# Output projection node by node with 512 moving columns, its first four weight tiles turned in the last attention step

### What is the reference?

```python
h = relu(layernorm(x))
# layer 0: q, k, v, each through two 1024x1024 products; 16 heads; a mask scattered from 6144 edges
out = softmax(q2 @ k2.T * scale + mask) @ v2
x = x + out @ wo.T + bo                      # the output projection
h = relu(layernorm(x))
# layer 1: u = h @ root + bias + sum over 8 relations of (mean over its edges of h) @ weight[r]
#          x = x + tanh(u) * z + h * (1 - z), z = [u, h] @ w_gate + b_gate
# layers 2 and 3: a mean-aggregating layer of two products each, a sparse product
```

### Which lines change?

The result of the projection is now made as rows: the activations of 128 nodes are stationary and 512 columns of the turned `wo` move, first for output columns 0 to 511 of the three node tiles, then for columns 512 to 1023. All eight turned tiles of `wo` are kept (four in the ring, four in new tiles `wo_t`). None is turned in the value projection, four in the last step of attention, four between the products. The bias is added to x by VectorE as a row; the result is not turned and not evicted by ScalarE, VectorE adds it to x from PSUM. The norm of a node tile runs when that tile's second half is added. The load of root blocks 4 to 7 stands ahead of the wait for the count scatters.

```diff
@@ loads
             load(T_WO, rows(wo), 1)
+            sp_.dma_start(brow[:, :], bo.partition_broadcast(P)).then_inc(S["brow_in"], 16)
...
             load(T_ROOT, rows(root), 1)
+            load(T_ROOT + RING, lambda i: root[bass.ds((i + RING) * P, P), :], 1)
             landed(sp_, counts_added, EC)
...
             relation_counts(0)
             relation_counts(1)
             weight_rows(0)
             weight_rows(1)
-            load(T_ROOT + RING, lambda i: root[bass.ds((i + RING) * P, P), :], 1)
@@ TensorE, value projection
-                    if KT - 3 <= j < KT - 1:
-                        turn_weight(g + 1, j + 3 - KT)
@@ TensorE, attention
+                if o + 1 == H:
+                    turn_output(0)
+                    turn_output(1)
                 if pair:
                     weigh_values(e - 1)
                 turn_probs(e, 2)
...
                 if o + 1 < H:
                     scores(pair + 1, 2)
+                else:
+                    turn_output(2)
                 turn_probs(o, 1)
                 turn_probs(o, 2)
+                if o + 1 == H:
+                    turn_output(3)
                 weigh_values(e)
@@ TensorE, output projection
-            for j in range(KT):
-                if j + 2 < KT:
-                    turn_weight(6, j + 2)
-                need(pe, S["y_evacuated"], j - 1)
-                column_tile(6, j, 0, None if j else pair_ready)
-                if j:
-                    turn_y(j - 1)
-            turn_y(KT - 1)
+            def output_blocks(f, nt, blocks):
+                for k in blocks:
+                    if f == 0 and nt == 0 and k >= KT - 2:
+                        pe.wait_ge(S["last_lo"], k - (KT - 3))
+                    for a, w in ((0, 0), (0, 1), (1, 0)):
+                        weight = (whi_all, wlo_all)[w] if f == 0 else wo_t[w]
+                        mm = pe.matmul(ps[:, NT * f + nt, :].rearrange("p (j o) -> p j o", j=RING),
+                                       acts[:, 0, a, k, P * nt:P * nt + P], weight[:, :, k, :],
+                                       start=k == 0 and a == w, stop=k == KT - 1 and a == 1, skip_group_check=True)
...
             pe.wait_ge(S["pair_lo"], KT - 2)
+            pe.wait_ge(S["w_lo"], T_WO + RING)
+            output_blocks(0, 0, range(KT - 2))
+            turn_output(4)
+            output_blocks(0, 1, range(KT - 2))
+            turn_output(5)
+            turn_output(6)
+            output_blocks(0, 2, range(KT - 2))
+            turn_output(7)
+            for nt in range(NT):
+                output_blocks(0, nt, range(KT - 2, KT))
...
+            pe.wait_ge(S["w_lo"], T_WO + KT)
+            output_blocks(1, 0, range(KT))
+            output_blocks(1, 1, range(KT))
+            first_tile(0)
+            output_blocks(1, 2, range(KT - 2))
+            first_tile(1)
+            output_blocks(1, 2, range(KT - 2, KT))
@@ ScalarE
-                act.activation(y_t[:, j % 2, :], ps[:, j % 2, 0:N], ACT.Identity,
-                               bias=bcol[:, T_WO + j:T_WO + j + 1]).then_inc(S["y_evacuated"], 1)
+            for j in range(RING, KT):
+                column_high(j)
+            for s in range(RING):
+                row_high_at(T_ROOT + s, T_WO + RING + W_CREDIT)
@@ VectorE
+            column_low(4)
             dve.wait_ge(S["x_in"], 16)
+            dve.wait_ge(S["brow_in"], 16)
+            for nt in range(NT):
+                add_bo(nt)
+            for j in range(RING + 1, KT):
+                column_low(j)
+            dve.wait_ge(S["x_biased"], NT)
+            for nt in range(NT):
+                add_y(0, nt)
+            for nt in range(NT):
+                y_stats(0, nt)
+            low_at(T_ROOT)
+            low_at(T_ROOT + 1)
+            add_y(1, 0)
+            y_stats(1, 0)
...
             var_of(1, 0)
+            low_at(T_ROOT + 2)
             norm_shift(1, 0)
+            low_at(T_ROOT + 3)
+            add_y(1, 1)
+            y_stats(1, 1)
             var_of(1, 1)
+            norm_shift(1, 1)
+            tile_turned_low(Y_H1, 0)
+            tile_turned_low(Y_H1 + 1, 1)
+            add_y(1, 2)
+            y_stats(1, 2)
             var_of(1, 2)
```

More of the change, by code:

```diff
@@ L88, in build @@
         brow = sb("brow", [P, D], F32)
-        bcol = sb("bcol", [P, 7 * KT], F32)
-        b_in = sb("b_in", [7 * KT, P], F32)
+        bcol = sb("bcol", [P, 6 * KT], F32)
+        b_in = sb("b_in", [6 * KT, P], F32)
         stats = sb("stats", [P, NT, 2, 6], F32)
@@ L98, in build @@
         raw = [sb(f"raw{i}", [P, D], F32) for i in range(RING)]
-        whi = [sb(f"whi{i}", [P, KT, P], F32R) for i in range(RING)]
-        wlo = [sb(f"wlo{i}", [P, KT, P], F32R) for i in range(RING)]
+        whi_all = sb("whi_all", [P, RING, KT, P], F32R)
+        wlo_all = sb("wlo_all", [P, RING, KT, P], F32R)
+        whi = [whi_all[:, i, :, :] for i in range(RING)]
+        wlo = [wlo_all[:, i, :, :] for i in range(RING)]
         wt = [xres[:, i, :] for i in range(2)]
@@ L136, in build @@
         sc = [sc_x[:, i, :, :] for i in range(2)] + [sc_more[:, i, :, :] for i in range(2)]
-        y_t = brow[:, 0:2 * N].rearrange("p (b n) -> p b n", b=2)
         with ExitStack() as scope:
-            h = sb("h", [P, NT, D], F32, scope)
+            sb("place_0", [P, 2, KT, N], F32R, scope)
+            wo_t = [sb(f"wo_t_{s}", [P, RING, KT, P], F32R, scope) for s in ("hi", "lo")]
+        with ExitStack() as scope:
+            u = sb("u", [P, NT, D], F32, scope)
             h_row = [sb(f"h_row_{s}", [P, NT, D], F32R, scope) for s in ("hi", "lo")]
-            h_t = [sb(f"h_t_{s}", [P, KT, N], F32R, scope) for s in ("hi", "lo")]
             mean_f = sb("mean_f", [P, 2, N], F32, scope)
@@ L147, in build @@
             inv = sb("inv", [P, N], F32, scope)
-            u = sb("u", [P, NT, D], F32, scope)
             w3 = [sb(f"w3_{s}", [P, NT, N], F32R, scope) for s in ("hi", "lo")]
+            h = sb("h", [P, NT, D], F32, scope)
+            h_t = [sb(f"h_t_{s}", [P, KT, N], F32R, scope) for s in ("hi", "lo")]
         tanh_u = rows_b[:, :, :].rearrange("p r c -> p (r c)").rearrange("p (t d) -> p t d", t=NT)
@@ L178, in build @@
             probs_turned pt_hi pt_lo pv_done spread_made spread_read pair_made pair_hi pair_lo last_lo
-            y_evacuated y_turned y_added
+            y_made y_added x_biased
             row_hi row_lo agg_ready agg_read mean_hi mean_lo
@@ L195, in build @@
         T_WO = 6 * KT
+        WO_BANK = (0, 2, 0, 2, 4, 6, 4, 6)
         T_ROOT = 7 * KT
@@ L437, in turn_tile, with turn_output @@
                 mm.then_inc(S["turned"], 1)
[L439 to L444, removed]
+            def turn_output(j):
+                pe.wait_ge(raw_in[j % RING], use_of_slot(6, j))
+                if j == 0:
+                    pe.wait_ge(S["scores_read"], H * NT)
+                if j in (2, 3):
+                    pe.wait_ge(S["w_lo"], T_WO + j - 1)
+                if j == 4:
+                    pe.wait_ge(S["pt_lo"], H * NT)
+                if j == 5:
+                    pe.wait_ge(S["pair_made"], H // 2)
+                    pe.wait_ge(S["spread_read"], H // 2)
+                if j > 5:
+                    pe.wait_ge(S["w_lo"], T_WO + j - 1)
                 for k in range(KT):
-                    mm = pe.transpose(ps[:, 4 - 2 * (j % 2) + k // 4, P * (k % 4):P * (k % 4) + P],
+                    mm = pe.transpose(ps[:, WO_BANK[j] + k // 4, P * (k % 4):P * (k % 4) + P],
                                       raw[j % RING][:, P * k:P * k + P], ident[:, :])
@@ L472, in _ @@
                 mm.then_inc(S["start_turned"], 1)
-            pe.wait_ge(S["bcol_in"], 16 * 7)
+            pe.wait_ge(S["bcol_in"], 16 * 6)
             pe.wait_ge(S["start_lo"], 1)
-            pe.transpose(ps[:, 2, 0:7 * KT], b_in[:, :], ident[0:7 * KT, 0:7 * KT]).then_inc(S["bcol_made"], 1)
+            pe.transpose(ps[:, 2, 0:6 * KT], b_in[:, :], ident[0:6 * KT, 0:6 * KT]).then_inc(S["bcol_made"], 1)
             pe.wait_ge(S["edge_cols"], 1)
@@ L507, in scores @@
                     pe.wait_ge(S["scores_read"], 4)
-                elif nt < 2:
-                    pe.wait_ge(S["w_lo"], T_WO + 1 + nt)
-                else:
+                elif nt == NT - 1:
                     pe.wait_ge(S["scores_read"], 2)
@@ L607, in _ @@
                     scores(pair + 1, 2)
+                else:
+                    turn_output(2)
                 turn_probs(o, 1)
                 turn_probs(o, 2)
+                if o + 1 == H:
+                    turn_output(3)
                 weigh_values(e)
             weigh_values(H - 1)
-            pe.wait_ge(S["scores_read"], H * NT)
-            pe.wait_ge(S["pair_lo"], KT - 2)
-            def pair_ready(k):
-                if k >= KT - 2:
-                    pe.wait_ge(S["last_lo"], k - (KT - 3))
@@ L635, in _ @@
-            turn_y(KT - 1)
+            def output_blocks(f, nt, blocks):
[7 more added lines that the diff above has]
```

(114 more changed lines are left out.)

### What does the profiler show before the change?

The page is one execution under the profiler, slowest core; times in us unless marked ns, Lnnn a source line. Parts: engine busy times, 40 slices in busy tenths (PEclk is TensorE's granted clock), DMA queues, the critical chain, the costliest instruction groups (busy, mean ns, idle before and its releaser), DMA issues.

```text
span 954.3 us, 13653 instructions
## 1 busy us (share of the span) xinstructions
PE 925.5 (97%) x4723; PEld 814.2 (85%) x4723; DVE 604.3 (63%) x998; ACT 368.5 (39%) x580; POOL 482.6 (51%) x431
## 2 busy tenths in 40 slices
PE   5999999998999978999999999999999999999998
PEld 4999999997889956888888888888888887887886
DVE  6989888876884433646566565656656656433645
ACT  6433333346884334223232332322224335323432
POOL 5443444555564543557576765757675700320363
PEclk9999999999999989999999999999999999999999
DMA  7998866561336336354444445453343443333412
GB/s 202 256 265 231 213 161 158 140 152 6 46 51 193 68 76 238 114 129 147 149 107 146 110 154 156 114 160 97 88 112 114 139 150 131 131 100 99 133 45 89
DMA packets 89795, 128.08 MB, mean 134 GB/s; under 512 B 34488, under 2 KB 67472, under 8 KB 89744
## 3 DMA queue, kind: packets, MB, share of 16 engines
q1 hardware_dynamic: 72640, 123.02, 42.7%
q0 software_dynamic: 15584, 0.11, 4.2%
q10 hardware_dynamic: 1520, 4.30, 1.3%
HBM read 116.65 MB, written 7.59 MB: 130 GB/s over the span
## 4 chain that ended last, share of the span: by engine, by line
PE 84%; DMA 7%; POOL 4%; issue 2%; DVE 2%; ACT 1%; SPq 0%; POOLq 0%; ACTq 0%
PE ps L643 46%; PE ps L458 21%; PE ps L717 8%; DMA count_d<-met,cell 4%; PE ps L586 2%; PE ps L528 2%; PE ps L515 2%; POOL count_d L1769 1%; DMA weight_d<-weight_sum,cell 1%; DMA raw<-in_L_gnn_root 1%; DMA b_in<-in_L_gnn_bo 1%; DVE wlo L1351 1%; PE ps L427 1%; POOL weight_d L1820 1%; PE ps L852 1%
## 5 line engine op out<-in xcount | busy, mean ns | idle before, releaser
L1351 DVE TENSOR_TENSOR wlo<-raw,whi 128x1024 fp32r<-128x1024 f32 x120 | 196.7, 1648 | 124.0 <-ACT whi L931 123.8
L458 PE MATMUL ps<-acts,whi 128*128 128x384 f32 (+1 forms) x896 | 230.8, 338 | 0.0
L458 PEld LDWEIGHTS ps<-acts,whi 128*128 128x128 f32 x896 | 162.7, 190 | 0.9 <-issue 0.8
L458 PE MATMUL ps<-acts,wlo 128*128 128x384 f32 (+1 forms) x448 | 150.7, 336 | 0.0
L1799 POOL TENSOR_TENSOR mean_lo<-mean_f,mean_hi 128x384 fp32r<-128x384 f32 x76 | 88.6, 1165 | 122.1 <-ACT mean_hi L1087 122.0
L1087 ACT ACTIVATE mean_hi<-mean_f 128x384 fp32r<-128x384 f32 x76 | 39.9, 525 | 275.5 <-DVE mean_f L1496 275.5
L643 PE MATMUL ps<-whi,mean_hi 128*128 128x512 f32 x452 | 141.0, 393 | 0.2 <-POOL mean_lo L1799 0.2
L643 PE MATMUL ps<-whi,mean_lo 128*128 128x512 f32 x452 | 140.1, 391 | 0.0
L643 PE MATMUL ps<-wlo,mean_hi 128*128 128x512 f32 x452 | 140.0, 391 | 0.0
L931 ACT ACTIVATE whi<-raw 128x1024 fp32r<-128x1024 f32 x120 | 124.9, 1049 | 23.5 <-PE ps L643 18.0
L1820 POOL DMA_INDIRECT weight_d<-weight_sum,cell x48 | 94.6, 1970 | 30.7 <-DMA weight_d<-weight_sum,cell 21.6
(11 more groups left out here) (200 smaller groups left out, 1508.2 us busy)
## 6 DMA issues: line engine op xcount, KB each, us to landing
raw<-in_L_gnn_weight SPq DMA_DIRECT2D x64, 512.0 KB, 3.4
rows_b<-rows_d SPq DMA_DIRECT2D x24, 384.0 KB, 5.3
raw<-in_L_gnn_w_gate SPq DMA_DIRECT2D x16, 512.0 KB, 3.4
raw<-in_L_gnn_W_self SPq DMA_DIRECT2D x16, 512.0 KB, 3.7
raw<-in_L_gnn_W_neigh SPq DMA_DIRECT2D x16, 512.0 KB, 3.9
count_d<-total_r SPq DMA_DIRECT2D x8, 576.0 KB, 5.2
rel_r<-count_d SPq DMA_DIRECT2D x8, 576.0 KB, 4.7
raw<-in_L_gnn_wq SPq DMA_DIRECT2D x32, 128.0 KB, 6.1
```

The source lines that it names most:

```text
L458: mm = pe.matmul(ps[:, j % 2, 0:N], stationary[j % RING][:, k, :], acts[:, a, moving, k, :], start=i == 0, stop=i == 3 * KT - 1)
L1351: dve.tensor_tensor(wlo_row[slot], raw[slot][:, :], whi_row[slot].bitcast(F32), ALU.subtract)\
```

### How long did it take before?

| | |
|---|---|
| time, median of 3 | 953.47 us (952.38 to 955.92) |
| profiled execution, its own time | 956.02 us |
| its span | 954.3 us |
| TensorE busy | 925.5 us (97%) |
| VectorE, ScalarE, GpSimd busy | 604.3, 368.5, 482.6 us |
| mean granted TensorE clock | 0.995 |
| chain that ended last | TensorE 84%, DMA 7%, GpSimd 4%, issue 2%, VectorE 2%, ScalarE 1% |

### What was predicted before the run?

TensorE was taken as the bound, with two pauses behind the projection. Relation 0 would start at 365.4 instead of 382.50 us, 17 us sooner; less 1 or 2 us of waiting, about 16 are kept: 937.5 us, range 933.5 to 944.

### What happened to the run time?

New time over old: 0.983, so faster.

| | before | after |
|---|---|---|
| time, median of 4 | 953.83 us | 937.66 us (936.63 to 939.28) |
| ratio to before, 95% interval | | 0.983 (0.9807 to 0.9854) |
| profiled execution, its own time | 956.02 us | 938.04 us |
| its span | 954.3 us | 936.3 us |
| TensorE busy | 925.5 us (97%) | 916.2 us (98%) |

The account below looks back on a forecast made before the run.

Parts of the forecast that it names:

- both pauses: Behind the output projection: root product waits for the norm of all eight column tiles; root blocks 4 to 7 wait for weights.
- The column work does not shrink, the turns of the result go: Output projection: eight units stay about 33 us either way; the eight turns of the result, 3.1 us, go.
- The projection starts at 297.5 us: Output projection start: 295.1 - 1.7 (value projection turns) + 3.5 (last attention step turns) + 0.6 (waiting), about 297.5 us.
- The extra waiting: Last attention step: the four added turns bring about 0.6 us of waiting on ScalarE and VectorE.
- The root product follows without a pause: After the projection ends at 334.0 us: norm of nodes 0 and 1 runs under node 2's products; root product ends 365.4.
- Relation 0 waits 1 or 2 us for its weights or means, because the count scatters do not move: Relation 0 start: scatters still end at 351 to 353 us, counts and first weights land some 10 us later; wait 1 or 2.
- The forecast wait: At relation 0: TensorE should wait 1 or 2 us for its weights or means, behind the count scatters.
- All of it is kept, and nothing is gained behind: Behind relation 0's start: the about 16 us left are all kept, since TensorE is busy without a break there.

### Why was the prediction right, and what it missed?

The forecast was 937.5 us and 937.66 us were measured. The mechanism held: both pauses went. Two waits, ahead of the projection and at relation 0, were forecast wrongly with little effect on the sum, and the closeness of the number is partly luck. The main cause of the gain is that TensorE no longer pauses between the output projection and relation 0, and it takes two edits together: the new projection, with the norm running under its last products, and the root weights loaded ahead of the wait for the count scatters. With that load moved alone the old kernel saved 2.5 us (ratio 0.9974); with all of the change but that load 6.1 us (0.9936); with both 16.2 us (0.983), 7.6 us more than the two apart (each of the three is known to 1 to 2.4 us either way). (The 6.1 us hold 1 to 2 us of faster relation products, see the last point of the list.) Without the earlier load TensorE came 11.46 us too soon to weights that had not landed.

- **The column work does not shrink, the turns of the result go.** Right. The projection took 37.29 us; 36.5 were forecast, and about 0.9 more are two turns of normed rows that now stand inside it (0.44 us each).
- **The projection starts at 297.5 us**, four turns into the last attention step, two out of the value projection, 0.6 us of waiting. It started at 297.66, but this is luck. The extra waiting did not come: TensorE's idle gap in the last attention step was 0.34 us, and 0.53 before. In its place the profile of the changed kernel has a stretch of half clock early in attention (mean clock 0.89 between 225 and 240 us, 1.00 before). In two other runs, the same program up to there and at full clock (1.00), the projection started 1.4 to 1.5 us sooner, at 296.1 and 296.3 us. So at the clock of before the start was forecast more than 1 us too late.
- **The root product follows without a pause.** Right: it started at 334.95 us (334.0 forecast), 7.8 us sooner than before. With the norm held back until the projection was done, relation 0 started 9.3 us later and the kernel saved 8.4 us instead of 16.2. So the early norm is worth 7.8 us; the earlier load, measured likewise by taking it back alone, is worth 10.1 (16.2 - 6.1). Part of both is the clock: in the stretch between projection and relation 0 it was 0.89 of the full 2.4 GHz before and 1.00 after. The Trainium skill, TensorE: Matmul & The Clock Gate, "What's actually happening", tells of such a gate with a half and a full rate that goes by how busy the engine is. The traces agree: with the load put back behind the scatters TensorE idled for 11.46 us, the granted clock was 0.50 in the first 3.7 us of the products behind, and 18 products took 6.50 us instead of 4.12.
- **Relation 0 waits 1 or 2 us for its weights or means, because the count scatters do not move.** This step failed in what is waited for. TensorE waited 0.64 us for the planes of counts, and these waited not for the scatters, over at 350.1 us, but for GpSimd's split of the normed rows (355.51 to 363.10), ahead of them on its engine. With that split moved ahead the wait for planes was gone (but VectorE was held up, and the kernel saved only 11.1 us). The forecast wait can be real: the scatters ended between 347.7 and 357.8 us in the eight traces, and where they ended at 354.0, with two tiles of `wo` turned in the value projection, TensorE waited 4.75 us for relation 0's counts and means. So two chains end within a few microseconds of TensorE, and the forecast saw one.
- **All of it is kept, and nothing is gained behind.** Kept, yes. But the relations ran 1.7 us faster (18 products of 512 columns in 4.08 us, 4.12 before), a term that was not in the sum. Widening one tile of the kernel before by 32 bytes per partition gave 4.09 us, and 1.0 us less from relation 0 to the end. So 1.0 of the 1.7 us is had by where the weight tiles lie, without the new projection; the rest is open.

The stages up to relation 0 gave 16.3 us in the two profiles, as forecast, and the whole of the profiles 18.0. That the medians gave 16.2 and so met the forecast to 0.2 us is partly luck. The 16.3 hold a half-clock stretch in attention that only one of the two profiles has, and the 1.7 us of the relations were in no sum. Executions of one kernel spread by up to 5 us, and the profiles of the eight programs differ in just such things: in the end of the scatters, and in the clock early in attention (0.77 to 0.89 between 225 and 240 us in three, 1.00 in five).

### What carries over to other kernels?

When an engine will arrive sooner, follow every chain that meets it there, and free the one that ends last in the same change: here the cheaper projection without the earlier load was worth 6 us of 16, and the earlier load without the cheaper projection 2.5. Order the last product of a stage so that the reduction behind it can start on a part of its rows. Before moving an operation of GpSimd into an idle stretch, look at what VectorE does in that stretch.

### What did the runs show of the hardware?

- **GpSimd and VectorE block each other on operands in SBUF.** VectorE's 128x1024 subtraction of two SBUF tensors took 9.24 us beside GpSimd's row split of 7.58 us, where the median of such subtractions is 1.23 us. It ended behind all three instructions of the split (348.04 + 9.24 = 357.28, against 347.67 + 7.58 = 355.25) and not between them. It goes the other way too: in the changed kernel VectorE's subtraction was running (354.89 to 356.11 us) when the split began at 355.51, and GpSimd's first instruction took 2.88 us, the next two 2.41 and 2.43. VectorE's subtractions with one input in PSUM, at 357.73 and 361.96 us beside the same split, took the 0.56 us that most of them take. The Trainium skill, SBUF — State Buffer, "SBUF: two separate sides", calls the port pair of the two an exclusive lock and not a split of bandwidth, for a VectorE operation with two SBUF inputs against a GpSimd operation that reads SBUF. The trace agrees that one stood still; which of GpSimd's instructions held it at each moment it does not show.
- **32 bytes in the place of a tile change the rate of matmuls.** When the raw and weight tiles of the kernel before moved by 32 bytes, 18 products of 512 columns went from 4.12 to 4.09 us. Of their three groups (modelled durations) two went from 391 to 389 ns, and the high x high group stayed at 392. Which tile matters was not tried.
- **A stream of small indirect DMAs ends at very different times.** The 48 count scatters ended at 352.8, 350.1, 357.8, 347.7, 353.1, 354.0, 349.8 and 352.6 us in the eight traces, over a range of 10 us, where the start of TensorE's projection moved by some 3 us. Why was not settled.
